# One-hot operands of a token routing laid out by token column, compared in fp16 pairs, and handed over in four parts

## The diff under test

Both one-hots and the values now have the token column as their outermost free dimension, so that the two operands of each product are contiguous. Position and value of a column are stored twice, side by side (posf, vals), so that each comparison reads pairs: the innermost dimension is 2 with step 1 in every operand. The slot one-hot is built in four instructions of 8 columns, each with its own signal, and TensorE waits for a part ahead of every eighth product. The two large iotas (46x32 and 128x32 numbers) give way to one of 128 numbers; the tile numbers come from a constant made at the start. Small buffers move within their tiles.

```diff
@@ -133,24 +133,22 @@
         rb = flatxb[:, 640:768].rearrange("p (c b) -> p c b", b=B)
         tile_e = xn[0:1, :, :].rearrange("p a d -> p (a d)")[:, 0:NT * E].rearrange("p (j e) -> p j e", e=E)
         flatQK = QK[:, :, :, :, :].rearrange("p q a b c -> p (q a b c)")
-        hot_tile = flatQK[:, 0:2 * B * NS].rearrange("p (j i) -> p j i", i=2 * B)
+        hot_tile = flatQK[:, 0:2 * B * NS].rearrange("p (i j d) -> p i j d", i=2 * B, d=2)
 
         notfirst = flatPT[:, 2048:2048 + E * B // 2].bitcast(fp16)
-        tile_nos = flatPT[:, 2112:2112 + NS * B].bitcast(fp16).rearrange("p (j i) -> p j i", i=2 * B)
-        slot_nos = wa[:, :, :, :].rearrange("p n k i -> p (n k i)").bitcast(fp16).rearrange("p (r i) -> p r i", i=2 * B)
+        slot_no = flatPT[:, 2112:2112 + P // 2].bitcast(fp16)
         b2b = stage[:, :, :].rearrange("p a (e d) -> p (a e d)", d=D)
-        hot_slot = flatPT[:, 0:2048].bitcast(fp16)\
-            .rearrange("p (r i) -> p r i", i=2 * B)
-        hot_val = flatQK[:, 2 * B * NS:2 * B * 4 * NS].rearrange("p (v j i) -> p v j i", v=3, i=2 * B)
+        hot_slot = flatPT[:, 0:2048].bitcast(fp16).rearrange("p (i r d) -> p i r d", i=2 * B, d=2)
+        hot_val = flatQK[:, 2 * B * NS:2 * B * 4 * NS].rearrange("p (i v j d) -> p i v j d", v=3, i=2 * B, d=2)
         flatqk = qkc[:, :, :, :].rearrange("p a k n -> p (a k n)")
         mask = flatqk[:, 0:128]
         pos = flatqk[:, 128:192].bitcast(fp32).rearrange("p (c b) -> p c b", c=2)
         posi = flatqk[:, 192:384].bitcast(i32).rearrange("p (c b) -> p c b", c=3)
-        posf = flatqk[:, 384:448].rearrange("p (c b) -> p c b", c=2)
-        vals = flatqk[:, 448:544].rearrange("p (c b) -> p c b", c=3)
-        slot_t = flatqk[:, 544:544 + 4 * NS].bitcast(fp32).rearrange("p (c j) -> p c j", c=2)
+        posf = flatqk[:, 384:512].rearrange("p (c i d) -> p c i d", c=2, d=2)
+        vals = flatqk[:, 512:704].rearrange("p (c i d) -> p c i d", c=3, d=2)
+        slot_t = flatqk[:, 704:704 + 4 * NS].bitcast(fp32).rearrange("p (c j) -> p c j", c=2)
         slot_w = flatqk[:, 896:896 + 2 * NS].bitcast(fp32)
-        tile_f = flatqk[0:1, 768:768 + 2 * NT].bitcast(fp32)
+        tile_f = flatqk[0:1, 1024:1024 + 2 * NT].bitcast(fp32)
         tile_exp = qrow[0:1, 0:2 * NT].bitcast(i32)
         idxg, idxs = wr[:, 0, 0:4].bitcast(i32), wr[:, 0, 4:6].bitcast(i32)
         xs = (xin, cin)
@@ -177,7 +175,7 @@
             s_ps m_red mm_ready mT_ps mT_ready st_ps exp_done pv_used po_ps on_ready oT_ps o_ready
             y_ps x1_ready ln2_stats rstd2 xn2_ready x2T_ps x2T_ready r_ps sc_ready
             c_setup c_pool c_ln1 c_rs1 c_mm c_on c_ln2 c_rs2 c_route
-            notfirst_ready nos_ready mask_ready gap_ready e_ready rank_ps hot_ready slot_ps routed
+            notfirst_ready mask_ready gap_ready e_ready rank_ps hot_ready slot_ps routed
             idxg_ready idxs_ready gT_ps gh_ready gl_ready h_ps gelu_done hh_done hl_done yy_ps yb_ready yy_ready
             added""".split()
         s = {n: sem(n) for n in names}
@@ -490,12 +488,10 @@
 
             attention_steps(pool, step)
             pool.wait_ge(s["po_ps"], B)
-            iota(tile_nos, [[1, NS], [0, 2 * B]], 0, 0)
+            link(iota(slot_no, [[1, P]], 0, 0))
             link(pool.memset(notfirst, 1.0))
             pool.affine_select(out=notfirst, in_=notfirst, compare_op=ALU.not_equal, fill=0.0, base=0,
                                pattern=[[0, E], [1, B]], channel_multiplier=0).then_inc(s["notfirst_ready"], 1)
-            pool.wait_ge(s["y_ps"], B)
-            iota(slot_nos, [[1, P], [0, 2 * B]], 0, 0).then_inc(s["nos_ready"], 1)
 
 
             pool.wait_ge(s["routed"], 1)
@@ -898,11 +894,16 @@
             pw = rb[:, 6:8, :]
             link(dve.reciprocal(rb[:, 6, :], rb[:, 6, :]))
             link(dve.tensor_tensor(rb[:, 7, :], rb[:, 5, :], rb[:, 6, :], ALU.mult))
-            link(dve.tensor_copy(vals[:, 1, :].rearrange("p (c b) -> p c b", c=2), pw))
-            dve.tensor_copy(vals[:, 0, :].rearrange("p (c b) -> p c b", c=2), tokval[:, :, :])
-            link(dve.tensor_tensor(vals[:, 2, :].rearrange("p (c b) -> p c b", c=2), pw,
-                                   vals[:, 1, :].rearrange("p (c b) -> p c b", c=2), ALU.subtract))
-
+
+            def in_pairs(v, c):
+                return v.unsqueeze(3).to_broadcast([P, c, v.shape[2], 2])
+
+            def by_pass(v):
+                return v.rearrange("p (c b) d -> p c b d", c=2)
+
+            link(dve.tensor_copy(by_pass(vals[:, 1, :, :]), in_pairs(pw, 2)))
+            dve.tensor_copy(by_pass(vals[:, 0, :, :]), in_pairs(tokval[:, :, :], 2))
+            link(dve.tensor_tensor(by_pass(vals[:, 2, :, :]), in_pairs(pw, 2), by_pass(vals[:, 1, :, :]), ALU.subtract))
 
             ranks, counts = pA[:, 0:P], pA[:, P:2 * P]
             flat = [ra[:, i, :, :].rearrange("p e b -> p (e b)") for i in range(3)]
@@ -925,15 +926,24 @@
             link(dve.tensor_copy(posi[:, 0, :], pos[:, :, :].rearrange("p c b -> p (c b)")))
             link(dve.tensor_scalar(posi[:, 1, :], posi[:, 0, :], 7, None, ALU.arith_shift_right))
             link(dve.tensor_scalar(posi[:, 2, :], posi[:, 0, :], P - 1, None, ALU.bitwise_and))
-            link(dve.tensor_copy(posf[:, :, :], posi[:, 1:3, :]))
-            def all_rows(v, n):
-                return v.unsqueeze(1).to_broadcast([P, n, 2 * B])
-
-            dve.wait_ge(s["nos_ready"], 1)
-            link(dve.tensor_tensor(hot_tile, tile_nos, all_rows(posf[:, 0, :], NS), ALU.is_equal))
+            link(dve.tensor_copy(posf[:, :, :, :], in_pairs(posi[:, 1:3, :], 2)))
+
+            def columns(v, i, n):
+                return v[:, i, :].unsqueeze(2).to_broadcast([P, i.stop - i.start, n, 2])
+
+            def numbers(v, i):
+                v = v.rearrange("p (j d) -> p j d", d=2)
+                return v.unsqueeze(1).to_broadcast([P, i.stop - i.start, v.shape[1], 2])
+
+            every = slice(0, 2 * B)
+            link(dve.tensor_tensor(hot_tile, numbers(tile_no[:, :], every),
+                                   columns(posf[:, 0, :, :], every, NS // 2), ALU.is_equal))
             for v in range(3):
-                dve.tensor_tensor(hot_val[:, v, :, :], hot_tile, all_rows(vals[:, v, :], NS), ALU.mult)
-            dve.tensor_tensor(hot_slot, slot_nos, all_rows(posf[:, 1, :], P), ALU.is_equal).then_inc(s["hot_ready"], 1)
+                dve.tensor_tensor(hot_val[:, :, v, :, :], hot_tile, columns(vals[:, v, :, :], every, NS // 2), ALU.mult)
+            for i in range(0, 2 * B, B // 2):
+                some = slice(i, i + B // 2)
+                dve.tensor_tensor(hot_slot[:, some, :, :], numbers(slot_no, some),
+                                  columns(posf[:, 1, :, :], some, P // 2), ALU.is_equal).then_inc(s["hot_ready"], 1)
 
             link(dve.tensor_tensor(tile_e, rc[0:1, 1, :].unsqueeze(1).to_broadcast([1, NT, E]),
                                    tile_no[0:1, 0:NT].unsqueeze(2).to_broadcast([1, NT, E]), ALU.is_le))
@@ -1232,9 +1242,11 @@
             pe.wait_ge(s["mask_ready"], 1)
             pe.matmul(pA[:, 0:P], trih[:, :], mask[:, :], start=True, stop=True)
             pe.matmul(pA[:, P:2 * P], onesh[:, :], mask[:, :], start=True, stop=True).then_inc(s["rank_ps"], 1)
-            pe.wait_ge(s["hot_ready"], 1)
             for i in range(2 * B):
-                ins = pe.matmul(pB[:, 0:3 * NS], hot_slot[:, :, i], hot_val[:, :, :, i].rearrange("p v j -> p (v j)"),
+                if i % (B // 2) == 0:
+                    pe.wait_ge(s["hot_ready"], i // (B // 2) + 1)
+                ins = pe.matmul(pB[:, 0:3 * NS], hot_slot[:, i, :, :].rearrange("p r d -> p (r d)"),
+                                hot_val[:, i, :, :, :].rearrange("p v j d -> p (v j d)"),
                                 start=(i == 0), stop=(i == 2 * B - 1))
             ins.then_inc(s["slot_ps"], 1)
             pe.wait_ge(s["w_lo"], 4 * E)
```

## What the kernel has to compute

```python
x = x + xcond_ref(layernorm(x), ctx, ctx, tau, side, ...)       # 16 heads
xf = layernorm(x).reshape(B * S, D)                             # 2048 tokens
scores = xf @ Wr + br
_, top_idx = top_k(scores, 2)
mask = one_hot(top_idx, 8).sum(-2) > 0
router_weights = softmax(where(mask, scores, -inf))
h = gelu(einsum('td,edp->etp', xf, W1) + b1[:, None, :])
y = einsum('etp,epd->etd', h, W2) + b2[:, None, :]
x = x + einsum('te,etd->td', router_weights, y)
```

## Where the time went without the edit

| | |
|---|---|
| time, three runs | 592.89, 593.28, 597.51 us |
| the profiled execution's own time | 596.89 us, span 595.2 us |
| mean granted clock of TensorE | 0.881 of full speed |
| PE, PEld busy | 473.1, 379.1 us |
| DVE, ACT, POOL busy | 324.6, 242.3, 260.8 us |
| end of the attention, routing, first gathers | about 284 to 324 us of the span |
| expert loop | about 324 us to the end |

### Its profile

The page is one execution under the profiler, slowest core; times in us unless marked ns, Lnnn a source line. Parts: engine busy times, 40 slices in busy tenths (PEclk is TensorE's granted clock), DMA queues, the critical chain, the costliest instruction groups (busy, mean ns, idle before and its releaser), DMA issues.

```text
span 595.2 us, 13763 instructions
## 1 busy us (share of the span) xinstructions
PE 473.1 (79%) x4527; PEld 379.1 (64%) x4528; DVE 324.6 (55%) x629; ACT 242.3 (41%) x510; POOL 260.8 (44%) x269
## 2 busy tenths in 40 slices
PE   3447778777777777877249999999999999999960
PEld 2324556555555555555125888888888988889850
DVE  6125558677776858584651655454464464564520
ACT  2224636373646455473002453353452442443510
POOL 6223426354545454441405144554545545544332
PEclk9856869697989888896558999999999999999995
DMA  4546455563737372621202122322332332333122
GB/s 123 179 118 153 141 150 171 132 181 113 201 106 208 102 187 83 174 94 33 88 0 57 34 41 43 53 46 42 54 51 37 60 44 39 58 46 45 21 26 26
DMA packets 44491, 52.99 MB, mean 89 GB/s; under 512 B 4488, under 2 KB 40808, under 8 KB 44328
## 3 DMA queue, kind: packets, MB, share of 16 engines
q1 hardware_dynamic: 35624, 40.46, 23.7%
q0 software_dynamic: 8832, 12.06, 12.9%
HBM read 35.72 MB, written 16.79 MB: 88 GB/s over the span
## 4 chain that ended last, share of the span: by engine, by line
PE 66%; DVE 16%; DMA 7%; issue 4%; ACT 4%; SPq 1%; POOL 0%; DVEq 0%; ACTq 0%; POOLq 0%
PE bank L985 20%; PE bank L1278 19%; PE bank L1027 4%; DVE mm L759 3%; PE bank L1040 3%; DVE mx L751 2%; PE bank L1066 2%; ACT PT L584 2%; PE bank L1256 2%; PE bank L1110 2%; PE bank L1071 2%; DVE rs L709 1%; DMA QK<-q_dram 1%; PE bank L1237 1%; PE bank L1067 1%
## 5 line engine op out<-in xcount | busy, mean ns | idle before, releaser
L1278 PE MATMUL bank<-w2h,QK 128*128 x736 | 124.1, 273 | 0.0
L985 PE MATMUL bank<-xc,w1h 128*128 128x256 f16 x736 | 121.8, 273 | 0.4 <-DVE xc L956 0.4
L1278 PE MATMUL bank<-w2l,QK 128*128 x368 | 100.3, 273 | 0.0
L985 PE MATMUL bank<-xc,w1l 128*128 128x256 f16 x368 | 100.3, 273 | 0.0
L671 ACT ACTIVATE PT<-bank,bcols 128x256 f32<-128x256 f32 x184 | 73.4, 475 | 12.3 <-PE bank L985 12.0
L985 PEld LDWEIGHTS bank<-xc,w1h 128*128 x736 | 71.9, 98 | 8.7 <-issue 0.6
L1278 PEld LDWEIGHTS bank<-w2h,QK 128*128 128x128 f16 x736 | 72.0, 98 | 8.3
L966 DVE TENSOR_TENSOR QK<-PT,QK 128x512 f16<-128x512 f32 x92 | 63.7, 692 | 7.6
L766 DVE TENSOR_TENSOR PT<-PT 128x512 f16<-128x512 f32 x48 | 35.1, 732 | 44.3 <-ACT PT L584 44.3
L524 POOL DMA_INDIRECT out_dram<-x,wr x24 | 38.9, 1621 | 44.8 <-DMA out_dram<-x,wr 37.0
L583 ACT ACTIVATE PT<-bank 128x512 f32<-128x512 f32 x64 | 38.4, 599 | 43.8 <-PE bank L1071 43.8
(11 more groups left out here) (172 smaller groups left out, 832.6 us busy)
## 6 DMA issues: line engine op xcount, KB each, us to landing
stage<-in_L_ffn_W_dram SPq DMA_DIRECT2D x32, 512.0 KB, 5.2
k_dram<-qkc SPq DMA_DIRECT2D x24, 128.0 KB
QK<-k_dram SPq DMA_DIRECT2D x16, 192.0 KB
q_dram<-qkc SPq DMA_DIRECT2D x24, 128.0 KB
QK<-q_dram SPq DMA_DIRECT2D x16, 192.0 KB
xn_dram<-xn SPq DMA_DIRECT2D x17, 128.0 KB, 3.1
xin<-in_x_dram SPq DMA_DIRECT2D x8, 256.0 KB, 3.5
cin<-in_ctx_dram SPq DMA_DIRECT2D x8, 256.0 KB, 5.3
```

The lines of the kernel that those rows point to most:

```text
L985: ins = pe.matmul(ps, lhs(a, k), rhs(b_, k), start=first and k == 0 and i == 0, stop=last and k == KT - 1 and i == 2)
L1278: ins = pe.matmul(ps, (hh, hl)[a][p][:, c, i * P:(i + 1) * P], (w2h, w2l)[b_][:, bass.ds(e2 * (FC * D) + c * D, D)], start=(c == 0 and a = ...
```

## Timing with the edit

Faster: a run takes 1.1% less time than it did.

| | before | after |
|---|---|---|
| time, median | 594.06 us (4 runs) | 588.08 us (587.1 to 588.89, 4 runs) |
| span of the profiled execution | 595.2 us | 585.7 us |
| mean granted clock of TensorE | 0.881 | 0.897 |

The ratio of after to before is 0.9889, 95% interval 0.9842 to 0.9936: about 6.6 us gained, between 3.8 and 9.4. Ratios are estimated from all undisturbed runs of both kernels, not from the two medians, which differ by 6.0 us.

What follows compares the result with a forecast made beforehand. It took the serial stretch of VectorE's one-hots and TensorE's products, on which every later step waits, to bound the kernel. Terms 0.6 - 0.15 + 1.6 + 3.7 + 0.2 = 6.0 us off 593.3 gave 587.3 us, range 584.8 to 590.8.

Steps and rivals of the forecast that it cites:

- The blame on both operands: 32 products on TensorE: the stride of 32 elements in both operands makes each take 0.25 us where 0.115 would do.
- The products' term: 32 products on TensorE: contiguous, 0.12 to 0.15 us each, 4.0 to 4.9 in all; 3.7 us saved in the sum.
- The early start: Start of the products: TensorE waits for only a quarter of the slot one-hot, so they start 1.6 us earlier.
- The iota's term: Last layer norm: GpSimd's large iota delays VectorE, 1.07 us against 0.42; a 128-number iota gives back about 0.6 us.
- The wider copies: Copies of positions and values ahead of the one-hots: they double in width and cost some 0.15 us more.
- The term behind the products: Fillers behind the products: a sooner clock rise ends them sooner; second gather limits this to 0.5 us, 0.2 taken.
- The other side: One-hot builds: pairs with broadcast middle dimensions lose VectorE's fast rate, 5.8 us about doubles; with strided-speed products, near 596 us.
- slow builds with fast products: Mild form of the other side, in one-hot builds and products: pairs slow, products fast, about 591 us; held likelier than 596.

## Afterwards

### Why the prediction was right, and where a term was off

The prediction was 587.3 us (584.8 to 590.8), the measured median 588.08, a ratio of 0.9889 to the kernel before. The way was right, and so was the choice of the stretch: the expert loop behind it took 271.4 us before and 271.3 after. Two terms of the sum were too small and one cause was in part wrong.

**The main cause.** The 32 routing products read their moving operand, 138 fp16 values, with a step of 32 elements (64 bytes). One followed the other every 0.247 us; contiguous, every 0.115 us, which is 138 columns at 1.2 GHz. The stretch of products fell from 8.07 to 3.47 us, 4.6 of the 7.5 us that the traces show between the last layer norm and the first expert product. With the kernel before and only the values laid out contiguously the products took 3.92 us; with only the weights laid out contiguously 7.64 us. So the moving operand's layout is the cause.

**The blame on both operands was wrong.** The prediction put the slow products down to the stride "in both operands". The weights had the same stride of 64 bytes, and with it alone the products followed each other every 0.116 us, as if nothing were strided. Only beside strided values did the weights' stride cost anything, 0.43 us in all (8.07 against 7.64). The Trainium skill, page "Advanced Engine Details and Errata", section "SBUF Cachelines", states lines of 16 bytes and a penalty where each access goes to another line. The trace agrees for the moving operand (0.247 against 0.115 us), and shows no such loss for the weights at the low clock once the values are contiguous. What strided weights cost beside contiguous values at the full clock no run shows.

**The products' term was too small: 3.7 us forecast, 4.6 measured.** 0.12 to 0.15 us a product was expected, 0.115 came, which makes 3.9 us for all; that accounts for 0.5 of the missing 0.9 us. The other 0.4 came from the clock, which rose to 1.00 within the last products of this one execution. It can't be counted on: in the kernel after with one signal for the whole slot one-hot, and in the kernel after with the iota of 1472 numbers put back, the products took 3.88 us, at a granted clock of 0.50 throughout.

**The early start was sized right: 1.6 us forecast, 1.61 measured.** The prediction let TensorE start behind a quarter of the slot one-hot, the products' weights, which VectorE now builds in four parts. VectorE's parts of 8 columns follow each other every 0.61 us, and 8 products take 0.92, so TensorE never waited for a later part. With one signal for all four parts the products started 1.81 us later, and the stretch took 2.2 us more.

**The iota's term was sized right: 0.6 us forecast, 0.66 measured.** The prediction read the slow last step of the layer norm as VectorE held up by GpSimd. That step took 1.07 us beside GpSimd's iota and 0.41 without it; with the iota of 1472 numbers put back it took 1.23 us. The Trainium skill, page "SBUF — State Buffer", section "Who interferes with whom", says that GpSimd shares a pair of ports with VectorE, which a tensor_scalar in a two-port mode can want, and that the one that comes second blocks wholly. The trace fits this: both times the step ended 0.15 to 0.29 us behind the iota. That the ports are the reason, and not something else that the two engines share, no run shows. The iota of 4096 numbers had no visible price: VectorE's tensor_tensor operations on 128x128 numbers took 0.29 us beside it, and 0.29 us without it.

**The wider copies: 0.15 us forecast, 0.11 measured.** Every position and value is now stored twice; from the routing's first reduction to the tile one-hot it took 10.48 us and not 10.37.

**The term behind the products was too small: 0.2 us forecast, 0.71 measured.** The prediction saw that GpSimd's second gather (the rows of the second tile) would bind, which it did: TensorE waits 1.74 us for it in the kernel after. It held that at most 0.5 us could come of fillers (products whose result nobody reads) that end sooner, and took 0.2 of that in doubt. The bound was near and the doubt was the mistake: 0.56 us came. Before, the first expert product waited for VectorE to finish the first tile's operand, at 323.64, and started 1.05 us behind the start of the second tile's transposes. After, with the clock at 1.00 when the fillers begin, they took 6.64 us instead of 8.02, the first tile's operand was done before the second gather landed, and the first expert product came 0.49 us behind the start of those transposes. The other 0.15 us lie in the landing of the gather, 8.79 us behind the products' end before and 8.64 after; the three variants of the kernel after (one signal, the iota put back, single values) had 8.63 to 8.71. Why it landed sooner isn't shown. The prediction also read the end of those transposes before the change as 323.2; by their row it is 323.40.

**The other side did not come, and the runs show why.** The prediction's danger was that comparing in pairs would lose VectorE's fast rate. In pairs, 1472 elements took 0.92 us, as before. With single values, the innermost step 0, they took 1.70 us and a part of 1024 took 1.15 instead of 0.61; that kernel kept 2.6 of the 7.5 us. The prediction had put slow builds with fast products at about 591 us, and this kernel, which has just that, took 590.8. The Trainium skill, page "VectorE: DVE Perf Modes", section "What auto-detection actually checks", asks for 16-bit tensors with a step of 1 or -1 for the mode that handles two elements at once. The traces agree for the innermost step: 1.70 us with 0 there, 0.92 with pairs, although the pairs' broadcast dimension outside them has step 0.

**Sum and time.** The terms made 6.0 us; the traces give 7.47 for the stretch, and the timed runs 6.6 (3.8 to 9.4). That the medians differ by just 6.0 us is luck: the terms were 1.5 us short of the stretch, and the runs of the kernel before, taken beside the experiments, lay between 588.8 and 599.1 us.

### What to carry to other kernels

Lay out the moving operand so that TensorE reads it contiguously, and compare the time from one product to the next in the trace with its columns over the clock: here 0.247 us against 0.115 gave the fault away. Build it in that order too: with only the values laid out anew and written by VectorE with a step, the products gained 4.15 us and the builds lost 17.1. Where a value must be repeated along the innermost dimension, store it twice and read pairs, which keeps the 16-bit rate. Then hand it over in parts that VectorE makes faster than TensorE uses them up.

### What the runs showed of the hardware

- A strided moving operand cost time and not cycles: products of 138 columns with a step of 64 bytes followed each other every 0.247 us at a granted clock of 0.50, and with 44 fillers put ahead of them the whole run of 32 lasted 8.06 us although 5.3 us of it were at 1.00. Contiguous ones followed the clock: 0.115 us at 0.50 and 0.062 at 1.00. So the stride cost a factor of 2.1 at the low clock and of 4 at the full one.
- The clock did not rise with strided products. It stayed at 0.50 through 8 us of them and rose 2.8 us into the fillers, and where the fillers ahead had brought it to 1.00 when they began, it fell to 0.50 after 5.3 us, though the profile counts PE as busy throughout. Behind the first contiguous product it rose after 2.9 us in the kernel after, 4.2 with one signal, 5.1 with only the values contiguous, 5.5 with the large iota back and 6.2 with single values, worked out from the mean granted clock of windows around the rise. Why it differs so much isn't shown.
- VectorE writing fp16 with a step of 128 or 138 elements took 4.5 us per 1000 elements (18.3 us for 4096, 6.7 to 6.9 for 1472), about eight times the 0.56 to 0.6 of contiguous writes whose inputs all have an innermost step of 1, and four times the 1.1 of contiguous writes with one input of innermost step 0.
